# Causal attention: two units of mixes and scores in a row, and the rotation's exchanged copy made by a transfer

**Profile.** The page is one execution under the profiler, slowest core; times in us unless marked ns, Lnnn a source line. Parts: engine busy times, 40 slices in busy tenths (PEclk is TensorE's granted clock), DMA queues, the critical chain, the costliest instruction groups (busy, mean ns, idle before and its releaser), DMA issues. The chain is left out here.

```text
span 2850.3 us, 29000 instructions
## 1 busy us (share of the span) xinstructions
PE 2514.2 (88%) x10104; PEld 1201.7 (42%) x10104; DVE 1813.5 (64%) x2559; ACT 1895.0 (66%) x1277; POOL 1777.0 (62%) x807
## 2 busy tenths in 40 slices
PE   4789998999998989998988485789999999999997
PEld 2333333334343434343333162345555455555553
DVE  6667676767676767676655374556665655656552
ACT  0699999999999999999999431223433333333343
POOL 0277777777777777777777522245656565655664
PEclk7899999999999999999999676799999999999997
DMA  4212122131221211311200003231222222222200
GB/s 136 59 38 80 36 67 50 40 80 34 51 68 36 72 46 40 80 36 46 57 12 12 8 1 89 56 72 40 56 52 45 63 51 57 51 49 53 49 20 20
DMA packets 87315, 143.02 MB, mean 50 GB/s; under 512 B 15219, under 2 KB 20851, under 8 KB 87171
## 3 DMA queue, kind: packets, MB, share of 16 engines
q1 hardware_dynamic: 87170, 141.17, 20.7%
HBM read 37.68 MB, written 27.28 MB: 23 GB/s over the span
## 5 line engine op out<-in xcount | busy, mean ns | idle before, releaser
L498 POOL TENSOR_TENSOR da_sums<-da_sums,da_weights 128x1024 f32<-128x1024 f32 x448 | 1069.2, 2387 | 171.3 <-ACT da_weights L473 134.4
L578 DVE TENSOR_SCALAR da_weights<-da_scores 128x1024 f32<-128x1024 f32 x512 | 625.3, 1222 | 371.4 <-PE da_scores L419 369.7
L1512 ACT ACTIVATE ca_weights<-ca_scores 128x512 f32<-128x512 f32 (+3 forms) x640 | 309.7, 532 | 621.4 <-PE ca_scores L1470 351.2
L434 PE MATMUL da_mixed<-da_weights,da_values 128*64 128x512 f32 x2048 | 593.6, 662 | 145.2 <-ACT da_weights L473 145.2
L1616 POOL TENSOR_TENSOR ca_sums<-ca_sums,ca_weights 128x1024 f32<-128x1024 f32 (+3 forms) x264 | 520.4, 1971 | 251.1 <-ACT ca_weights L1512 243.5
L418 PE MATMUL da_scores<-da_q_high,da_k_both 128*128 128x512 f32 x1024 | 517.2, 505 | 9.2 <-DMA da_q_low<-da_aux 5.8
L463 ACT ACTIVATE da_weights<-da_weights 128x4096 f32<-128x4096 f32 x128 | 456.4, 3614 | 101.4 <-DVE da_weights L578 101.0
L1667 DVE TENSOR_REDUCE ca_maxima<-ca_found 128x1 f32<-128x512 f32 (+3 forms) x640 | 367.8, 606 | 176.0 <-PE ca_found L1393 101.8
L471 ACT ACTIVATE da_weights<-da_weights,da_eps 128x4096 f32<-128x4096 f32 (+1 forms) x96 | 464.8, 4842 | 0.4
L473 ACT ACTIVATE da_weights<-da_weights 128x4096 f32<-128x4096 f32 (+1 forms) x96 | 457.0, 4760 | 9.1 <-ACT da_weights L471 0.4
L419 PE MATMUL da_scores<-da_q_low,da_k_both 128*128 128x512 f32 x1024 | 417.6, 408 | 0.0
(11 more groups left out here) (165 smaller groups left out, 2490.8 us busy)
## 6 DMA issues: line engine op xcount, KB each, us to landing
k_store<-da_top SPq DMA_DIRECT2D x128, 128.0 KB
da_k_both<-k_store SPq DMA_DIRECT2D x32, 512.0 KB
da_q_high<-da_top SPq DMA_DIRECT2D x128, 128.0 KB
ca_k_both<-ca_top SPq DMA_DIRECT2D x128, 128.0 KB, 2.3
ca_q_high<-ca_top SPq DMA_DIRECT2D x128, 128.0 KB, 2.3
k_store<-da_rest SPq DMA_DIRECT2D x64, 128.0 KB
da_q_low<-da_rest SPq DMA_DIRECT2D x64, 128.0 KB
ca_k_both<-ca_rest SPq DMA_DIRECT2D x64, 128.0 KB, 2.3
```

What stands on the lines that cost most here:

```text
L434: last = pe.matmul(mixed[rows, t % 2, :], values[:, p % 2, c, rows], weights[:, u % RING, half * QB:(half + 1) * QB], start=c == 0, stop=c ...
L498: pool.tensor_tensor(total, total, weights[:, u % RING, :], ALU.add).then_inc(summed, 1)
L578: dve.tensor_scalar(weights[:, g % RING, :], scores[:, g % 2, :], -2.0, 0.0, ALU.mult, ALU.max).then_inc(clipped, 1)
L1512: act.activation(weights[:, g % RING, h, c0:QB], scores[:, k % BANKS, c0:QB], ACT.Exp, scale=SCALE).then_inc(weighed, 1)
```

**Old kernel.**

| | before |
|---|---|
| median of 3 runs | 2852.45 us (2850.94 to 2854.27) |
| the profiled execution, time | 2852.25 us |
| its span | 2850.3 us |
| TensorE busy | 2514.2 us (88%) |
| VectorE busy | 1813.5 us (64%) |
| ScalarE busy | 1895.0 us (66%) |
| GpSimd busy | 1777.0 us (62%) |

**Task.**

```python
def rotate(x):
    x1 = x[..., ::2]
    x2 = x[..., 1::2]
    return jnp.stack([-x2, x1], axis=-1).reshape(x.shape)
q, k = q * cos + rotate(q) * sin, k * cos + rotate(k) * sin
scores = jnp.einsum('bhqd,bhkd->bhqk', q, k)
scores = jnp.where(causal[None, None], -jnp.inf, scores)
attn = jax.nn.softmax(scores / math.sqrt(DK), axis=-1)
out = jnp.einsum('bhqk,bhkd->bhqd', attn, v)
return out.transpose(0, 2, 1, 3).reshape(Bx, Sx, H * DV) @ wo.T + bo
```

**Patch.**

- The exchanged projections (KB, QB) are gone, and their weights and biases with them. ScalarE copies the projection with its bias from PSUM to `raw` in SBUF, and two transfers write its even partitions to the odd ones of `swapped` and the other way round. VectorE multiplies `swapped` by the sine and `raw` by the cosine and adds them there.
- The list of work goes by two units: A, A, then four half units of scores (an S is now one head of a unit), with the pieces set between them. Scores run four units ahead of the mixes instead of two.
- A third bank of PSUM goes to the search of the maxima (FINDS), and one less to the other pieces (SIDES).
- The phases of a rotation (rotate, round, low part, moves) are set on each engine by counts of half units after the projection.

```diff
-CA_K, CA_Q, CA_V, CA_B, CA_BV = 0, 2 * P, 4 * P, 5 * P, 5 * P + 4
-CW = 6 * P + 4
+CA_K, CA_Q, CA_V, CA_B, CA_BV = 0, P, 2 * P, 3 * P, 3 * P + 2
+CW = 4 * P + 2
...
-    LAG = 2
-    FINDS = 2
-    SIDES = 3
+    LAG = 4
+    FINDS = 3
+    SIDES = 2
...
-    part = sb("part", [P, QB])
+    raw = sb("raw", [P, 2, QB])
+    swapped = sb("swapped", [P, QB])
...
-    HEAVY = ("KA", "KB", "QA", "QB", "V")
-    PE_COST = {"KA": 1.0, "KB": 1.0, "QA": 1.0, "QB": 1.0, "V": 1.2, "M": 0.4, "X": 0.27, "D": 1.0, "O": 1.2}
-    DVE_COST = {"KA": 0.8, "KB": 1.5, "QA": 0.8, "QB": 1.5, "V": 0.8, "M": 0.0, "X": 0.7, "D": 0.0, "O": 0.8}
-    SEARCHES = 3
+    HEAVY = ("K", "Q", "V")
+    PE_COST = {"K": 1.0, "Q": 1.0, "V": 1.2, "M": 0.4, "X": 0.27, "D": 1.0, "O": 1.2}
+    DVE_COST = {"K": 3.8, "Q": 3.8, "V": 0.8, "M": 0.0, "X": 0.7, "D": 0.0, "O": 0.8}
+    TURNS = 4
+    SLACK = 0.3
+    SEARCHES = 2
     EARLY = 12.0
-    HELD = {"KB": 4.5, "QB": 4.5, "M": 0.8, "D": 4.5}
+    HELD = {"M": 0.8, "D": 4.5}
+    TURN_AFTER, ROUND_AFTER, REST_AFTER = 3, 6, 7
...
+        program += [("S", k) for k in range(2 * LAG)]
         later = deque()
-        for g in range(TOTAL + 8):
-            for atom in ("A", "S"):
-                h = g if atom == "A" else g + LAG
+        for g in range(0, TOTAL + 8, 2):
+            for h in (g, g + 1):
                 if h < TOTAL:
-                    if atom == "S" and where(h)[3] == 0:
-                        prepare(step_of[h])
-                    program.append((atom, h))
+                    program.append(("A", h))
                     now += 0.1 + (spans[h] - 0.1) / 2
-                    if atom == "A" and h + 1 == first[step_of[h] + 1]:
+                    if h + 1 == first[step_of[h] + 1]:
                         later.append((g + 4, ("D", step_of[h])))
-                main = starts[min(g, TOTAL)]
-                if atom == "A" and searches and searches[0][0][0] == "M" and searches[0][1] <= main:
-                    if finds[-1] + 0.4 <= now and banks[0] <= now:
-                        put(searches.popleft()[0])
-                if atom == "A" and later and later[0][0] <= g and banks[0] <= now:
-                    piece = later.popleft()[1]
-                    put(piece)
-                    if piece[0] == "D":
-                        later.append((g + 4, ("O", piece[1])))
-                for _ in range(2 if atom == "A" else 0):
-                    if not rotations or rotations[0][1] > main or banks[0] > now:
-                        break
-                    piece = rotations[0][0]
-                    if piece[0][0] == "Q" and piece[1] >= SLOTS and g < first[piece[1] - SLOTS + 1] - LAG:
-                        break
-                    put(rotations.popleft()[0])
-                for _ in range(SEARCHES if atom == "S" else 2):
-                    if not searches or searches[0][0][0] != "X":
-                        break
-                    if searches[0][1] > main + (EARLY if atom == "S" else 0.0):
-                        break
-                    if moved.get(searches[0][0][1], 1e9) > now or finds[0] > now:
-                        break
-                    put(searches.popleft()[0])
+            main = starts[min(g + 1, TOTAL)]
+            if marks and ready[marks[0]] <= now and banks[0] <= now:
+                put(marks.popleft())
+            if later and later[0][0] <= g and banks[0] <= now:
+                piece = later.popleft()[1]
+                put(piece)
+                if piece[0] == "D":
+                    later.append((g + 4, ("O", piece[1])))
+            for _ in range(TURNS):
+                if not rotations or rotations[0][1] > main or banks[0] > now:
+                    break
+                piece = rotations[0][0]
+                if piece[0][0] == "Q" and piece[1] >= SLOTS and g < first[piece[1] - SLOTS + 1] - LAG:
+                    break
+                put(rotations.popleft()[0])
+            for k in range(2 * (g + LAG), 2 * (g + LAG) + 4):
+                look()
+                if k < 2 * TOTAL:
+                    if k % 2 == 0 and where(k // 2)[3] == 0:
+                        prepare(step_of[k // 2])
+                    program.append(("S", k))
+                    now += 0.05 + (spans[k // 2] - 0.1) / 4
+                if k % 4 == 3:
+                    look()
...
+        def swap(n):
+            wait_used(("Q" if n % 2 == 0 else "K", (n - 1) // 2))
+            if n > 1:
+                sp.wait_ge(joined, n - 1)
+            sp.dma_start(swapped[0:P:2, :], raw[1:P:2, n % 2, :]).then_inc(swap_done, 16)
+            sp.dma_start(swapped[1:P:2, :], raw[0:P:2, n % 2, :]).then_inc(swap_done, 16)
...
+            sp.wait_ge(rested, 2 * t + 1)
...
+                swap(2 * t + 1 + (kind == "Q"))
+                pending += [(scored + ROUND_AFTER, "top", piece), (scored + REST_AFTER, "rest", piece)]
+                pending.sort(key=lambda entry: entry[0])
...
-            if kind == "KA":
+            if kind == "K":
                 if t % BLOCKS == 0:
                     pe.wait_ge(loaded_w[t // BLOCKS % 2], 16 * (t // BLOCKS // 2 + 1))
                 project(piece, CA_K)
-            elif kind == "KB":
-                project(piece, CA_K + P)
-            elif kind == "QA":
+            elif kind == "Q":
                 project(piece, CA_Q)
-            elif kind == "QB":
-                project(piece, CA_Q + P)
...
+            if k >= BANKS:
+                pe.wait_ge(weighed, k - BANKS + 1)
+            out = scores[:, k % BANKS, :]
+            pe.matmul(out[:, c0:QB], k_both[:, p % 2, h, 0, keys], q_high[:, t % SLOTS, h, c0:QB],
+                      start=True, stop=False)
+            last = pe.matmul(out[:, c0:QB], k_both[:, p % 2, h, 1, keys], q_low[:, t % SLOTS, h, c0:QB],
+                             start=False, stop=u < 4 * j)
+            if u >= 4 * j:
+                last = pe.matmul(out[:, c0:c0 + P], identity_b[:, :], masks[:, 0:P], start=False, stop=True)
+            last.then_inc(score_full, 1)
...
+        def weigh(k):
...
+            if g >= RING and h == 0:
...
-        def round_keys(t):
-            bank = bank_of(("KB", t))[0]
-            if t:
-                act.wait_ge(top_moved[1], 16 * TOP_MOVES * t)
-                used, n = bank_of(("QB", t - 1))
-                act.wait_ge(side_free[used], n + 1)
-            act.wait_ge(joined, 2 * t + 1)
-            act.activation(top[:, :], side[:, bank, :], ACT.Copy).then_inc(rounded, 1)
...
+        def copy_raw(piece, n):
+            out, free = wait_side(piece)
+            if n > 2:
+                act.wait_ge(rested, n - 2)
+            at = CA_B + (piece[0] == "Q")
+            act.activation(raw[:, n % 2, :], out, ACT.Identity,
+                           bias=head_w[:, piece[1] // BLOCKS % 2, at:at + 1]).then_inc(free, 1)
+
+        def round_part(t, n):
+
+            kind = (n - 1) % 2
+            if n > 1:
+                act.wait_ge(top_moved[1 - kind], 16 * TOP_MOVES * (t + kind))
+                act.wait_ge(rested, n - 1)
+            act.wait_ge(joined, n)
+            act.activation(top[:, :], raw[:, n % 2, :], ACT.Copy).then_inc(rounded, 1)
...
+                copy_raw(what, 2 * what[1] + 1 + (what[0] == "Q"))
+                pending.append((scored + ROUND_AFTER, what))
...
-        def times_cosine(piece, at):
-            t = piece[1]
-            out, free = wait_side(piece)
+        def rotate(t, n):
+            own = raw[:, n % 2, :]
+            dve.wait_ge(swap_done, 32 * n)
             dve.wait_ge(loaded_r[t % BLOCKS], 16)
-            dve.scalar_tensor_tensor(part[:, :], out, bias(t, at), columns(t, 0), ALU.add, ALU.mult).then_inc(free, 1)
-
-        def add_sine(piece, cosine, at, n):
-            t = piece[1]
-            out, _ = wait_side(piece)
-            dve.scalar_tensor_tensor(out, out, bias(t, at), columns(t, 1), ALU.add, ALU.mult).then_inc(swung, 1)
+            dve.tensor_tensor(swapped[:, :], swapped[:, :], columns(t, 1), ALU.mult).then_inc(swung, 1)
+            dve.tensor_tensor(own, own, columns(t, 0), ALU.mult).then_inc(cosined, 1)
             dve.wait_ge(swung, n)
-            bank, k = bank_of(cosine)
-            dve.wait_ge(side_free[bank], k + 1)
-            dve.tensor_tensor(out, out, part[:, :], ALU.add).then_inc(joined, 1)
+            dve.wait_ge(cosined, n)
+            dve.tensor_tensor(own, own, swapped[:, :], ALU.add).then_inc(joined, 1)
+
+        def low_part(n):
             dve.wait_ge(joined, n)
-
-        def low_part(piece, n):
-            bank = bank_of(piece)[0]
             dve.wait_ge(rounded, n)
-            dve.tensor_tensor(rest[:, :], side[:, bank, :], top[:, :].bitcast(F32),
-                              ALU.subtract).then_inc(side_free[bank], 1)
+            dve.tensor_tensor(rest[:, :], raw[:, n % 2, :], top[:, :].bitcast(F32), ALU.subtract).then_inc(rested, 1)
...
```

(188 more changed lines are left out.)

**Estimate beforehand.** TensorE, busy 637.5 of 650 us, was taken to bound the causal stage. Projections removed 69 us, plus passages saved 20, minus new waits and a later first step 22, gave 67 us off: 2785 us, range 2750 to 2838.

**After the run.** Slower: a run takes 5.7% more time than it did.

| | before | after |
|---|---|---|
| median, first measurement | 2852.11 us | 3013.86 us (3012.92 to 3016.31) |
| ratio, 95% interval | | 1.0568 (1.0549 to 1.0586) |
| profiled execution: time, span | 2852.25, 2850.3 us | 3012.92, 3011.1 us |

The kernel is slower, by 162 us. All of it lies in the causal attention; in the layers ahead of it the busy times of the lines agree within 2 us. Views by stretch say what kind of time it is: the causal stage from 1724 us to about 27 us before the end of the span (length, busy time of TensorE, its weight loads, VectorE, ScalarE, GpSimd; granted clock, DMA share, GB/s), first before, then after.

What follows compares the result with a forecast made beforehand.

Steps and rivals of the forecast that it cites:

- 64 ScalarE copies and 128 transfers, off the path: Causal stage: the work added by the change, which the prediction took not to delay TensorE directly.
- VectorE's 372 of 650 us: Causal stage before the change: VectorE's work in a stretch where TensorE is busy 637.5 of 650 us.
- The term for new waits, 22 us: Causal stage: loss allowed for new waits of TensorE and a later first step, 22 us.
- The gain forecast, 69 and 20 us: TensorE, causal stage: 69 us from 64 projections removed, 20 us from 160 score-mix passages saved at 0.12 us each.
- The 1.08 us for a projection: TensorE's time per projection before: 77.6 us over 72 projections (144 records); 64 of them give 69 us.
- The pairing: Two units at a time halve TensorE's passages from scores to mixes and back: 160 saved, 0.12 us each, 20 us.
- The rival named for slower: Longer chain keeps each of 32 steps' first search or score waiting 3.7 us: 118 us lost, about 2881 us; slower 0.12.
- The ring of weights: Ring of eight: a longer lag leaves GpSimd, at 2.37 us per full unit, less slack as units come sooner.

**Why the prediction was wrong.**

It said 67 us faster, 2785 us; the kernel takes 3013.9 us, 162 us more than before.

**The main cause.** The rotation moved from PSUM to SBUF, and VectorE's operations with both inputs in SBUF wait until the running sum of GpSimd has ended. The 256 operations of the rotations took 344 us, 185 before. VectorE works in order, the maxima that free TensorE's search banks stand behind the rotation, and TensorE stood idle 159 us more in the causal stage, 104 us of it in that wait (3.4 us before, 107.8 after). With GpSimd's sums cut to 64 columns and nothing else touched, 138 of the 162 us came back; the same cut was worth 5 us in the kernel before. In the trace of the changed kernel the 114 operations that met no sum took 0.68 to 0.69 us, and the 142 that overlapped one 2.08 us at the median. The Trainium skill, "SBUF — State Buffer", section "Who interferes with whom", says that a VectorE instruction with two SBUF inputs contends with a GpSimd instruction that reads SBUF, and calls the pair of ports that the two engines share an exclusive lock; the trace agrees, with operations of 0.68 us that took up to 3.63 us, and ended 0.3 to 0.5 us behind the sums of GpSimd in two places looked at.

**The second cause.** A rotation cannot start until its two transfers have landed, 2.6 us after the first issue at the median, although 41 of the 64 pairs were issued within 0.12 us of the end of ScalarE's copy. VectorE stood 113 us in front of rotations for them, and the maxima with it; 82 of the 113 us lie behind the issue, 25 ahead of the end of the copy, and 7 in between, where SyncE was late (by 4.5 us in one place, behind another transfer of its list). Without the transfers, and with whole sums, 23 us of this standing were left and 97 us of the time came back. The two overlap: alone they give 138 and 97 us, together 200 us (2813.4 us). Of the 200, between 103 and 138 belong to GpSimd's sums and between 62 and 97 to the transfers, depending on which is taken away first.

**The step that failed** is the sentence "64 ScalarE copies and 128 transfers, off the path". It read VectorE's 372 of 650 us as room, and counted what is added to each engine, but not where VectorE's unchanged number of operations now reads from (185 us became 344), nor what stands behind them in VectorE's list. The term for new waits, 22 us, measured 159 us of added idle time.

**The gain forecast, 69 and 20 us, was too large but real.** With both causes away TensorE was busy 65 us less than before, not 89. The 1.08 us for a projection was the length of a pair of records, which overlaps what follows: in the trace before, a projection starts at 2400.33 us and the next kind of work at 2401.29 us, 0.96 us later. For 64 projections that is 61 us, an estimate from this one place. The pairing was worth 26 us of TensorE's busy time (forecast 20): that is what was lost when the second mix was moved back, in a kernel with a mean clock of 0.89. The two make 87 us and not the 65; what takes the rest is not shown. In the changed kernel nothing is left to see of the 65 us, because TensorE's matmuls run at a lower clock after stops: granted 0.92 instead of 1.00 over 2140 to 2790 us, and 0.50 directly after one stop of 5.5 us, where the same kind of matmul took 0.63 us instead of 0.40. The clock of that stretch came back to 1.00 when the stops went. An estimate of what it costs: with both causes away TensorE was busy 958.7 us in the causal stage at a mean clock of 0.96; at the 0.89 of the changed kernel that would be 1034 us, and 1025.0 were measured, so the lower clock takes back about the 65 us gained. No run separates it from the stops.

**The rival named for slower** had the right engine but the wrong wait. It put the loss on the first search or score of a step, which waits for the moved keys and queries. These waits of the searches are 39.7 us after and 19.3 before, nearly all of it at the first steps, and those of the scores for the low part of the queries 10.9 and 13.0 us. The stop comes in the midst of the searches, for a bank that VectorE has not read yet.

**The ring of weights**, feared because of the longer lag, did not matter: ScalarE waited 7.4 us for GpSimd in all.

**What stays open.** With both causes away the kernel is 36 us faster, and not 65: 27 us more idle time than before remain, with 34.1 us of waiting for moved keys at the start and 14.6 us for ScalarE's exponentials as its largest waits. An earlier issue of the transfers on SyncE was not tried; by the trace it would spare VectorE only about 7 of its 113 us, an estimate. Issued by ScalarE they made the kernel 20 us slower, since the exponentials then waited.

**What to carry to other kernels.**

When work moves from PSUM to SBUF, look at what GpSimd does at that time: a VectorE operation with both inputs in SBUF is priced with the rest of the GpSimd operation that it meets, not with its own length. A transfer set between two engines costs its time to landing even where it is issued at once. An engine busy half of the time is still on the path if it works in order and the bottleneck's buffers are freed behind the lengthened piece; ask what stands behind it, and price TensorE's work by the spacing of starts, not by the length of a record.

**What the runs showed of the hardware.**

The wait for GpSimd is seen as length of VectorE's operation, not as idle time: 676 ns at the shortest, 2306 at the median and 2866 at the longest for the product with the cosine, so a mean much above the shortest is the sign to look for. GpSimd pays too: three sums in a row took 2.63 us each between VectorE's operations, and the sums of full length 2.44 us on the mean, 2.37 us before. VectorE's operations with one input in PSUM kept their length beside the same sums, 699 to 700 ns over all 64 of the sum of the two products (L1645 before), 26 of which overlap one.
